# Four projection blocks loaded into the experts' space, and K of the first sequence gathered in two halves

## The chip, the cores and the metric

One Trainium2 chip, all eight cores, each with its own share of the batch and no communication between them. The metric is the device time of the slowest core, in microseconds; 209.63 is the median of three runs of the kernel before (209.37 to 209.92).

## What is computed

A batch of 32 sequences of 32 tokens with 512 channels in fp32; a core has 4 sequences, that is T = 128 tokens. Four residual layers follow one another:

```
x = x + (x @ B[adapter].T) @ A[adapter].T                        # L0, rank 16
x = x + x @ weight[expert].T                                      # L1, a 512x512 expert per sequence
x = x + x @ W.T + 0.5 * (x @ lora_A[label]) @ lora_B.T            # L2, rank 32
q, k, v = x @ Wq.T, x @ Wk.T, x @ Wv.T                            # L3: 32 query heads, 8 key heads, 128 wide
q, k = rope(rmsnorm(q)), rope(rmsnorm(k))
k_all, v_all = concat(cache pages of the sequence, new keys/values)   # 512 + 32 keys
x = x + softmax(q @ k_all.T * scale, masked beyond the length) @ v_all @ Wo.T
```

## The kernel before, in words

**Engines and order.** The order of the work on each engine is written out by hand, one function per engine, with semaphores between them. L0 to L2 run first and leave the tokens, transposed, in `x3_t`. L3's weights are 20 blocks of 128 partitions by 2048 fp32 (BW, L37), which is 1.05 MB each. Blocks 0 and 1 are K, 2 and 3 are V, 4 to 11 are Q, and 12 to 19 are the output projection. TensorE calls `project(m)` (L838) once per block 0 to 11, four products of 512 columns each (a product shows as two MATMUL records, so a block shows as eight), all at the line of the helper `mm`, L779. Between or amid the blocks it transposes the rotated K and Q of an earlier block (`turn_qk`, L873). Behind block 9 comes `turn_k(0)` (L892), the first transposes of the cached keys of sequence 0; blocks 10 and 11 stand between the first attention steps. From there 32 units (4 sequences by 8 key heads) of scores, softmax and values follow, then the output product.

**Space.** `w_in` is a ring of four blocks. Block m lies in slot m % 4. The experts' weights `w_exp` (32 KB a partition) lie where the cache buffers of sequence 1, `k_buf1` and `v_buf1`, come later. TensorE's products on `w_exp` are done when `l1_done` is raised.

**SyncE (SP) issues the blocks** in a loop (L277 to L294). Blocks 0 to 3 are asked for right behind L2's weight `w2`. A later block waits until the block four places earlier has been used:

```
                old = m - WRING
                if 0 <= old < NPRO:
                    sp.wait_ge(proj_done, old + 1)
                sp.dma_start(w_in[:, m % WRING], a["l3_w"][m]).then_inc(w_ready[m % WRING], 16)
```

Ahead of block 7 two small transfers (L275) put the new values of sequences 0 and 1, 131 KB each, beside the cached ones; they wait for ScalarE's copies of V.

**GpSimd (POOL) gathers** the cached keys and values with indirect DMAs (L306). Keys of sequence 0 come in four gathers of 0.52 MB, one token row of 4 KB for each of 128 partitions. The four wait for blocks 0, 3, 4 and 5 to have landed, so that they don't get ahead of them. After them POOL waits for the new keys' low halves, places new keys for units 0 and 1 (L339, L340), then does the second half of RoPE for blocks 4 and later (L251, L252), and between these issues the gathers of V of sequence 0, and K and V of sequence 1.

The other sequences' K are gathered whole, V likewise, each with 16 KB a partition (2.1 MB).

**Names that the change and the prediction touch:** `w_in`, `w_exp`, `w_ready`, `k0_idx` (rows of the gathers, computed on VectorE at L562), `k_in`, `load_new_values`, `project`, `turn_k`, `split_high_ahead` (POOL) and `split_high` (ScalarE), which wait for blocks of the output projection.

Of the kernel before, what the change touches and what calls it, by code (L numbers as in the profile page):

```python
# [14 lines left out]
I32 = mybir.dt.int32  # L15
ALU = mybir.AluOpType
# [7 lines left out]
KC = DM // P  # L24
HD = 128
HALF = HD // 2
HQ, HK = 32, 8
REP = HQ // HK
PAGES, PSIZE, NPP = 64, 32, 16
# [4 lines left out]
VCH = L // P  # L34
KB, VB, QB, OB = 2, 2, 8, 8
NPRO = KB + VB + QB
BW = KC * 512  # L37
UNITS = B * HK
WRING = 4
# [38 lines left out]
def build(nc, a, out):  # L78
    with ExitStack() as ctx:
        def sb(name, shape, dt=F32):  # L80
            return ctx.enter_context(nc.sbuf_tensor(name, [P] + shape, dt))

        def sem(name):
            return ctx.enter_context(nc.semaphore(name))

        x_t, x3_t = sb("x_t", [KC, T]), sb("x3_t", [KC, T])
# [3 lines left out]
        ids = sb("ids", [T_N], I32)  # L90
        e_idx = sb("e_idx", [B], I32)
        kv_idx = sb("kv_idx", [B], I32)
        k0_idx = sb("k0_idx", [VCH], I32)
        len_b = sb("len_b", [B])
        mask0, mask2, mask24 = sb("mask0", [B]), sb("mask2", [B]), sb("mask24", [B])
        pos = sb("pos", [1])
# [20 lines left out]
        def place(name, shape, dt=F32):  # L117
            t = nc.alloc_sbuf_tensor_at(name, [P] + shape, dt, offset=at[0])
            size = mybir.dt.size(dt)
            for n in shape:  # L120
                size *= n
            at[0] += -(-size // 32) * 32
            return t
# [30 lines left out]
        at[0] = second  # L154
        w_exp = place("w_exp", [B, KC, DM])
        assert at[0] <= caches_end

        ps = ctx.enter_context(nc.psum_tensor("ps", [P, 8, 512], F32))

# [18 lines left out]
        v_in = [sem(f"v_in{b}") for b in range(B)]  # L178
        vn_in = [sem(f"vn_in{b}") for b in range(B)]
        w_ready = [sem(f"w_ready{r}") for r in range(WRING)]  # L180
        out_stored = sem("out_stored")
        setup, idx_ready, masks_ready = sem("setup"), sem("idx_ready"), sem("masks_ready")
        rad_ready, sin_ready, tables_ready = sem("rad_ready"), sem("sin_ready"), sem("tables_ready")
# [26 lines left out]
        def chunk(c):  # L210
            return slice(512 * c, 512 * (c + 1))
# [9 lines left out]

        def seqs(ap):
            return ap.rearrange("p (b t) -> p b t", t=S)

        def unit(ap, s):

# [28 lines left out]
        @block.sync  # L255
        def _(sp):
            sp.dma_start(ids[:], a["ids"]).then_inc(ids_in, 16)
            sp.dma_start(x_t[:], a["x_t"]).then_inc(x_in, 16)
            sp.dma_start(w0b[:], a["l0_b"]).then_inc(w0b_in, 16)
            sp.dma_start(w0a[:], a["l0_a"]).then_inc(w0a_in, 16)  # L260

            sp.dma_start(w2b[0:R2], a["l2_b"]).then_inc(w2b_in, 16)
            sp.dma_start(w2a[:], a["l2_a"]).then_inc(w2a_in, 16)
            sp.dma_start(norm_w[:], a["norms"]).then_inc(norm_in, 16)

            sp.wait_ge(exp_in[0], 16 * B)
            sp.dma_start(w2[:], a["l2_w"]).then_inc(w2_in, 16)

            def load_new_values(b):
                sp.wait_ge(v_copied, VB)  # L270
                sp.wait_ge(v_padded, b % 2 + 1)
                if b >= 2:

                    sp.wait_ge(pv_done, HK * (b - 1))
                sp.dma_start(v_buf[b % 2][0:S, VCH], v_tok[S * b:S * (b + 1)]).then_inc(vn_in[b], 16)  # L275

            for m in range(NPRO + OB):  # L277
                if m == KB + VB + 3:
                    load_new_values(0)
                    load_new_values(1)  # L280
                elif NPRO <= m < NPRO + WRING:

                    sp.wait_ge(pv_done, (HK // 2, 2 * HK - 4, SPLIT_FROM - 3, SPLIT_FROM - 1)[m - NPRO])
                old = m - WRING
                if 0 <= old < NPRO:

                    sp.wait_ge(proj_done, old + 1)
                elif old >= NPRO:

                    for c in range(KC * (old - NPRO + 1) - 2, KC * (old - NPRO + 1)):  # L290
                        w_low_ready(sp, c)
                sp.dma_start(w_in[:, m % WRING], a["l3_w"][m]).then_inc(w_ready[m % WRING], 16)  # L292
                if m in (NPRO, NPRO + 1):
                    load_new_values(m - NPRO + 2)  # L294

            for h in range(2):
                cols = slice(DM // 2 * h, DM // 2 * (h + 1))
                sp.wait_ge(y_copied, h + 1)
                sp.dma_start(out[:, cols], out_sb[:, cols]).then_inc(out_stored, 16)
            sp.wait_ge(out_stored, 32)  # L300
# [3 lines left out]
        def _(pool):  # L304
            def gather(dst, table, rows, done):
                pool.indirect_dma_start(dst, None, table, bass.IndirectOffsetOnAxis(rows, 0)).then_inc(done, 16)  # L306
# [10 lines left out]
            def gather_keys(b):  # L317
                gather(k_buf[b][:].rearrange("p c n -> p (c n)"), a["k_rows"], kv_idx[:, b:b + 1], k_in[b])
# [4 lines left out]
            def split_high_ahead(c):  # L323

                q, part = c // KC, c % KC
                if c == 0:

                    pool.wait_ge(kt_done, HK)
                if part == 0:
                    pool.wait_ge(w_ready[q], 16 * (NPRO // WRING + 1))  # L330
                nc.gpsimd.tensor_copy(w_hi[:, q % 2, chunk(part)], w_in[:, (NPRO + q) % WRING, chunk(part)]).then_inc(w_hi_pool, 1)

            def place_new_keys(s):

                b, k = s // HK, s % HK
                if s >= 2:

                    pool.wait_ge(s_done, s - 1)
                nc.gpsimd.tensor_copy(k_hi[:, s % 2, L:KEYS], kn_hi[:, k, seq(b)])  # L339
                nc.gpsimd.tensor_copy(k_lo[:, s % 2, L:KEYS], kn_lo[:, k, seq(b)]).then_inc(kn_placed, 1)  # L340
# [3 lines left out]
            nc.gpsimd.memset(v_buf[1][:, VCH], 0.0).then_inc(v_padded, 1)  # L344

            pool.wait_ge(idx_ready, 3)
            for c, (ring, blocks) in enumerate(((0, 1), (3, 1), (0, 2), (1, 2))):

                pool.wait_ge(w_ready[ring], 16 * blocks)
                gather(k_buf[0][:, c], a["k_tokens"], k0_idx[:, c:c + 1], k_in[0])  # L350
            pool.wait_ge(kn_lo_done, KB)
            place_new_keys(0)
            place_new_keys(1)
            for n in range(4, KB + QB):
# [4 lines left out]
                elif n == 8:  # L359
                    place_new_keys(2)  # L360
            place_new_keys(3)
            gather_keys(1)
            place_new_keys(4)
            gather_values(1)
# [29 lines left out]
        def _(act):  # L394
# [86 lines left out]
            def split_high(c):  # L481

                q, part = c // KC, c % KC
                m = NPRO + q
                if part == 0:
                    act.wait_ge(w_ready[m % WRING], 16 * (m // WRING + 1))
                    if q >= 2:

                        act.wait_ge(y_done, q - 1)
                nc.scalar.copy(w_hi[:, q % 2, chunk(part)], w_in[:, m % WRING, chunk(part)]).then_inc(w_hi_done, 1)  # L490
# [46 lines left out]
        def _(dve):  # L537
# [20 lines left out]
            dve.wait_ge(idx_ready, 2)  # L558


            for c in range(VCH):
                ins = nc.vector.tensor_scalar(k0_idx[:, c:c + 1], kv_idx[:, 0:1], float(VCH), float(c), ALU.mult, ALU.add)  # L562
            ins.then_inc(idx_ready, 1)

            dve.wait_ge(const_in, 16)
# [211 lines left out]
        def _(pe):  # L777
            def mm(o, lhsT, rhs, start, stop):
                return nc.tensor.matmul(o, lhsT, rhs, start=start, stop=stop)  # L779
# [56 lines left out]


            def project(m, amid=None):  # L838
                pe.wait_ge(w_ready[m % WRING], 16 * (m // WRING + 1))
                old = max((o for o in range(m) if PROJ[o] == PROJ[m]), default=None)  # L840
                if old is not None:

                    if KB <= old < KB + VB:
                        pe.wait_ge(v_copied, old - KB + 1)
                    else:
                        pe.wait_ge(roped, (old if old < KB else old - VB) + 1)
                for kc in range(KC):
                    if m == 0 and kc % 2 == 0:
                        pe.wait_ge(l2_added, kc // 2 + 1)
                    if kc == 2 and amid:  # L850
                        amid()
                    ins = mm(ps[:, PROJ[m]], x3_t[:, kc], w_in[:, m % WRING, chunk(kc)], kc == 0, kc == KC - 1)
                ins.then_inc(proj_done, 1)

            def add_residual():
# [20 lines left out]
            def turn_k(s):  # L876

                b, k = s // HK, s % HK
                if k == 0:
                    pe.wait_ge(k_in[b], 16 * (VCH if b == 0 else 1))  # L880
                if s == 0:

                    pe.wait_ge(roped, KB + 3)
                elif s < 4:
                    pe.wait_ge(k_lo_done, s)
                elif s == 4:

                    pe.wait_ge(roped, KB + QB)
                else:
                    pe.wait_ge(k_lo_done, s - 1)  # L890
                for c in range(VCH):
                    ins = nc.tensor.transpose(ps[:, KT_BANK[s], tile(c)], k_buf[b][:, c, tile(k)], ident)  # L892
                ins.then_inc(kt_done, 1)
# [160 lines left out]
```

## Time and profile before

| | |
|---|---|
| median of three runs | 209.63 us (209.37 to 209.92) |
| profiled execution: its own time | 211.39 us |
| profiled execution: span of its slowest core (core 4) | 209.6 us |
| spans of all cores | 203.6 to 209.6 us |
| PE busy | 183.8 us, 88% of the span |
| VectorE, ScalarE, GpSimd busy | 129.6, 115.4, 61.6 us |
| DMA | 45.41 MB, mean 217 GB/s |

The span runs from the first to the last instruction of a core; the execution's own time is 1.8 us longer than the span of its slowest core. PE's share of busy time is an average over stages that have different limits: ahead of 20 us it mostly waits for the experts' gathers, from 33 to 77 us it works on projection blocks, and then on attention. The page covers the slowest core; single cores are asked about as well, since they differ mainly in the stage of the projection blocks.

### The profile page before, as it was taken

The page shows a single profiled execution, that of the slowest core. Times are in us where ns is not written, and L with a number is a line of the kernel's source. Part 1 is how long each engine was busy: PE and PEld are TensorE (multiplying, and loading weights), DVE is VectorE, ACT ScalarE, POOL GpSimd, SP SyncE. Part 2 cuts the span into 40 slices and gives each one's busy share as a digit, 9 for nine tenths or more (in the row PEclk, how much of TensorE's full clock was granted, in tenths as well). Part 3 has the DMA queues.
Part 4 walks back from the last instruction along what each step waited for, and adds up shares of the span by engine and source line. Part 5 has one row for each costly group of instructions (what it writes and reads, how often), then busy time and mean ns, then how long its engine had stood idle before and what let it go on. Part 6 is the DMA issues. An engine that isn't in the chain of part 4 may idle for free.

```text
span 209.6 us, 3464 instructions; the slowest of 8 cores (203.6 to 209.6 us)
## 1 busy us (share of the span) xinstructions
PE 183.8 (88%) x1156; PEld 150.4 (72%) x1156; DVE 129.6 (62%) x344; ACT 115.4 (55%) x307; POOL 61.6 (29%) x121
## 2 busy tenths in 40 slices
PE   3611999979869999959999999999999899999994
PEld 3510286434324446649899999999999899999993
DVE  2060050650693699888877677877777988337770
ACT  2005100612751567766775877777777676547761
POOL 4750101013012242353310324125221894002220
PEclk9999999999996999999999999999999999999999
DMA  5999999999999607207999693946425444202801
GB/s 111 300 321 319 243 297 314 300 366 317 288 383 331 231 11 288 113 2 244 306 324 324 238 378 75 360 191 219 210 52 180 175 161 142 103 0 83 317 0 50
DMA packets 7056, 45.41 MB, mean 217 GB/s; under 512 B 992, under 2 KB 1504, under 8 KB 3456
## 3 DMA queue, kind: packets, MB, share of 16 engines
q1 hardware_dynamic: 4416, 24.13, 35.2%
q0 software_dynamic: 2480, 20.97, 28.9%
q8 instruction: 9, 0.15, 0.3%
q10 hardware_dynamic: 144, 0.10, 0.2%
q14 instruction: 7, 0.06, 0.1%
HBM read 44.41 MB, written 0.26 MB: 213 GB/s over the span
## 4 chain that ended last, share of the span: by engine, by line
PE 62%; DMA 24%; DVE 4%; issue 3%; ACT 3%; SPq 2%; POOL 1%; ACTq 0%; DVEq 0%
PE ps L779 48%; DMA w_in<-in_l_w 17%; PE ps L920 8%; DMA w_exp<-in_l_w,e_idx 6%; PE ps L892 5%; PE ps L873 2%; POOL w_exp L306 1%; DVE sm L682 1%; SPq L292 1%; DMA ids<-in_ids 1%; DVE pr L694 1%; ACT k_hi L455 1%; ACT sq_out L426 1%; DVE k_lo L718 1%; SPq L275 1%
## 5 line engine op out<-in xcount | busy, mean ns | idle before, releaser
L779 PE MATMUL ps<-w_in,x_t 128*128 128x512 f32 x96 | 45.1, 610 | 4.2 <-DMA w_in<-in_l_w 4.2
L779 PE MATMUL ps<-pt,v_buf 128*128 128x128 f32 x320 | 41.0, 275 | 0.0
L779 PEld LDWEIGHTS ps<-pt,v_buf 128*128 128x128 f32 x320 | 38.2, 192 | 0.2 <-issue 0.2
L779 PEld LDWEIGHTS ps<-w_in,x_t 128*128 128x128 f32 x96 | 17.5, 195 | 23.3 <-issue 16.7
L718 DVE TENSOR_TENSOR k_lo<-ps,k_hi 128x512 fp32r<-128x512 f32 x32 | 22.1, 690 | 16.5 <-ACT k_hi L455 15.8
L473 ACT COPY pt<-ps 128x640 f32<-128x640 f32 x32 | 22.1, 692 | 11.9 <-PE ps L920 11.9
L426 ACT ACTIVATE sq_out<-ps 128x128 f32<-128x128 f32 x40 | 11.1, 278 | 24.3 <-PE ps L779 23.4
L464 ACT ACTIVATE pr<-sm,sm_min 128x544 f32<-128x544 f32 x32 | 24.1, 752 | 0.4 <-DVE sm_min L682 0.4
L779 PE MATMUL ps<-k_hi,qo_hi 128*128 128x288 f32 x64 | 21.7, 339 | 2.8 <-DVE k_lo L718 2.8
L920 PE MATMUL ps<-consts_sb,pr 128*128 128x128 f32 x160 | 22.9, 274 | 0.5 <-DVE pr L694 0.5
L682 DVE CUSTOM_DVE_ANT_0 sm<-ps,mask 128x544 f32<-128x544 f32 x32 | 22.9, 715 | 0.5 <-issue 0.5
L245 POOL TENSOR_TENSOR w_lo<-w_in,w_hi 128x512 fp32r<-128x512 f32 x11 | 15.2, 1393 | 25.8 <-ACT w_hi L490 25.0
L339 POOL CAST k_hi<-kn_hi 128x32 fp32r<-128x32 f32 x32 | 7.0, 219 | 49.7 <-PE ps L779 41.1
L694 DVE TENSOR_SCALAR pr<-pr,row_inv 128x544 f32<-128x544 f32 x32 | 19.7, 616 | 1.1
L920 PEld LDWEIGHTS ps<-consts_sb,pr 128*128 128x128 f32 x160 | 18.1, 140 | 1.4 <-DVE pr L694 0.9
L892 PE MATMUL ps<-consts_sb,k_buf 128*128 128x128 f32 x128 | 19.1, 273 | 0.0
L455 ACT CAST k_hi<-ps 128x512 fp32r<-128x512 f32 x32 | 18.3, 573 | 0.9 <-PE ps L892 0.9
L779 PE MATMUL ps<-k_lo,qo_hi 128*128 128x288 f32 x64 | 18.5, 289 | 0.0
L779 PE MATMUL ps<-k_hi,qo_lo 128*128 128x288 f32 x64 | 18.4, 287 | 0.0
L479 ACT CAST qo_hi<-ps 128x128 fp32r<-128x128 f32 x32 | 8.5, 266 | 15.1 <-PE ps L779 15.1
L245 DVE TENSOR_TENSOR w_lo<-w_in,w_hi 128x512 fp32r<-128x512 f32 x21 | 13.4, 693 | 3.6 <-ACT w_hi L490 3.6
L892 PEld LDWEIGHTS ps<-consts_sb,k_buf 128*128 128x128 f32 x128 | 15.0, 141 | 0.6 <-issue 0.5
(100 smaller groups left out, 306.5 us busy)
## 6 DMA issues: line engine op xcount, KB each, us to landing
w_in<-in_l_w SPq DMA_DIRECT2D x20, 1024.0 KB, 10.2
w<-in_l_w SPq DMA_DIRECT2D x1, 1024.0 KB, 7.3
v_buf<-v_tok SPq DMA_DIRECT2D x4, 128.0 KB, 5.5
w2a<-in_l_a SPq DMA_DIRECT2D x1, 320.0 KB
x_t<-in_x_t SPq DMA_DIRECT2D x1, 256.0 KB
w0b<-in_l_b SPq DMA_DIRECT2D x1, 256.0 KB, 5.0
w0a<-in_l_a SPq DMA_DIRECT2D x1, 256.0 KB
out<-r_out SPq DMA_DIRECT2D x2, 128.0 KB, 1.8
```

The costliest lines, as they stand in the source:

```text
L245: ops.tensor_tensor(w_lo[:, q % 2, chunk(part)], w_in[:, (NPRO + q) % WRING, chunk(part)], w_hi[:, q % 2, chunk(part)].bitcast(F32), ALU.s ...
L426: nc.scalar.activation(sq_out[:], ps[:, PROJ[m], tile(h)], ACT.Square, accum_out=stat[:, n % 2, SQ, h:h + 1]).then_inc(sq_done, 1)
L455: nc.scalar.copy(k_hi[:, s % 2, 0:L], ps[:, KT_BANK[s]]).then_inc(k_hi_done, 1)
L464: nc.scalar.activation(pr[:, s % 2, 0:KEYS], sm[:, s % 2], ACT.Exp, bias=sm_min[:, s % 2:s % 2 + 1], scale=-1.0, accum_out=row_sum[:, s % ...
L473: nc.scalar.copy(pt[:, s % 2], ps[:, PT_A:PT_B + 1].rearrange("p b n -> p (b n)")[:, 0:KPAD]).then_inc(pt_copied, 1)
L479: nc.scalar.copy(unit(qo_hi, s), ps[:, O_BANK, 0:P]).then_inc(o_hi_done, 1)
L682: nc.vector.tensor_tensor_reduce(out=sm[:, p], in0=ps[:, 0:2].rearrange("p b n -> p (b n)")[:, SC:SC + KEYS], in1=mask[:, b % 2], scale=-S ...
L694: nc.vector.tensor_scalar(pr[:, p, 0:KEYS], pr[:, p, 0:KEYS], row_inv[:, p:p + 1], None, ALU.mult).then_inc(p_normed, 1)
L718: nc.vector.tensor_tensor(k_lo[:, s % 2, 0:L], ps[:, KT_BANK[s]], k_hi[:, s % 2, 0:L].bitcast(F32), ALU.subtract).then_inc(k_lo_done, 1)
L779: return nc.tensor.matmul(o, lhsT, rhs, start=start, stop=stop)
L892: ins = nc.tensor.transpose(ps[:, KT_BANK[s], tile(c)], k_buf[b][:, c, tile(k)], ident)
L920: ins = nc.tensor.transpose(o, pr[:, s % 2, tile(c)], ident)
```

## The change

It does five things.

1. A second buffer of four blocks, `w_more`, lies where `w_exp` lay. Projection blocks 4 to 7 go there instead of into the ring's slots 0 to 3, and have semaphores of their own. Blocks 8 to 11 then take the ring's slots for the second time.
2. SP asks for blocks 4 to 7 as soon as `l1_done` is raised, with no wait for a used block. Block 8 waits for block 0 to have been used, and so on to block 11, which waits for block 3.
3. The new values of sequences 0 and 1 are loaded behind block 11's request, no longer ahead of block 7's.
4. K of sequence 0 comes in two gathers of 1.05 MB, of 8 KB a partition, instead of four. They wait for blocks 4 and 6 to have landed.
5. POOL's gather of K of sequence 1, whose buffer now shares space with `w_more`, first waits until eight blocks have been used.

```diff
-        k0_idx = sb("k0_idx", [VCH], I32)
+        k0_idx = sb("k0_idx", [2], I32)
...
+        at[0] = second
+        w_more = place("w_more", [WRING, BW])
+        assert at[0] <= caches_end
...
+        def block_home(m):
+            return w_more[:, m - WRING] if WRING <= m < 2 * WRING else w_in[:, m % WRING]
+
+        def block_ready(m):
+            if WRING <= m < 2 * WRING:
+                return more_ready[m - WRING], 16
+            return w_ready[m % WRING], 16 * max(m // WRING, 1)
...
             for m in range(NPRO + OB):
-                if m == KB + VB + 3:
-                    load_new_values(0)
-                    load_new_values(1)
+                if m == WRING:
+                    sp.wait_ge(l1_done, 1)
                 elif NPRO <= m < NPRO + WRING:
                     sp.wait_ge(pv_done, (HK // 2, 2 * HK - 4, SPLIT_FROM - 3, SPLIT_FROM - 1)[m - NPRO])
-                old = m - WRING
+                old = m - (WRING if m >= NPRO else 2 * WRING)
                 if 0 <= old < NPRO:
                     sp.wait_ge(proj_done, old + 1)
...
-                sp.dma_start(w_in[:, m % WRING], a["l3_w"][m]).then_inc(w_ready[m % WRING], 16)
+                sp.dma_start(block_home(m), a["l3_w"][m]).then_inc(block_ready(m)[0], 16)
+                if m == NPRO - 1:
+                    load_new_values(0)
+                    load_new_values(1)
...
-            for c, (ring, blocks) in enumerate(((0, 1), (3, 1), (0, 2), (1, 2))):
-                pool.wait_ge(w_ready[ring], 16 * blocks)
-                gather(k_buf[0][:, c], a["k_tokens"], k0_idx[:, c:c + 1], k_in[0])
+            for h, m in enumerate((KB + VB, KB + VB + 2)):
+                pool.wait_ge(*block_ready(m))
+                gather(k_buf[0][:, 2 * h:2 * h + 2].rearrange("p c n -> p (c n)"), a["k_pairs"], k0_idx[:, h:h + 1], k_in[0])
...
             place_new_keys(3)
+            pool.wait_ge(proj_done, 2 * WRING)
             gather_keys(1)
...
-            for c in range(VCH):
-                ins = nc.vector.tensor_scalar(k0_idx[:, c:c + 1], kv_idx[:, 0:1], float(VCH), float(c), ALU.mult, ALU.add)
+            for h in range(2):
+                ins = nc.vector.tensor_scalar(k0_idx[:, h:h + 1], kv_idx[:, 0:1], 2.0, float(h), ALU.mult, ALU.add)
...
-                    ins = mm(ps[:, PROJ[m]], x3_t[:, kc], w_in[:, m % WRING, chunk(kc)], kc == 0, kc == KC - 1)
+                    ins = mm(ps[:, PROJ[m]], x3_t[:, kc], block_home(m)[:, chunk(kc)], kc == 0, kc == KC - 1)
```

All waits on `w_ready` go through `block_ready(m)`, and `turn_k(0)` waits for two gathers instead of four.

## Rows read from the trace of the kernel before

**Rows 1.** Spans and granted clock of three of the eight cores

```profile
core 4: 209.6 us, clock 0.992
...
core 6: 206.3 us, clock 1.000
core 7: 203.6 us, clock 1.000
```

**Rows 2.** Waits of PE on core 4: total us, times, longest

```profile
PE ps L779 <- DMA w_in<-in_l_w: 4.2, 3, 2.3
```

**Rows 3.** PE's timeline, core 4: start, us, what, idle before it

```profile
32.98 10.46 PE L779 MATMUL ps<-w_in,x_t 128*128 128x512 f32 x24
44.71 3.70 PE L779 MATMUL ps<-w_in,x_t 128*128 128x512 f32 x8 [1.26 <-DMA w_in<-in_l_w]
...
56.78 1.98 PE L779 MATMUL ps<-w_in,x_t 128*128 128x512 f32 x4 [0.62 <-DMA w_in<-in_l_w]
...
63.19 2.56 PE L779 MATMUL ps<-w_in,x_t 128*128 128x512 f32 x4 [2.27 <-DMA w_in<-in_l_w]
...
76.76 0.60 PE L892 MATMUL ps<-consts_sb,k_buf 128*128 128x128 f32 x4
```

**Rows 4.** PE's timeline, core 6: blocks 0 and 7, first transposes of K

```profile
33.82 13.90 PE L779 MATMUL ps<-w_in,x_t 128*128 128x512 f32 x32
...
61.56 1.98 PE L779 MATMUL ps<-w_in,x_t 128*128 128x512 f32 x4 [1.76 <-DMA w_in<-in_l_w]
...
73.45 0.60 PE L892 MATMUL ps<-consts_sb,k_buf 128*128 128x128 f32 x4
```

**Rows 5.** PE's timeline, core 7: blocks 0, 7 and 8, first transposes of K

```profile
32.63 13.90 PE L779 MATMUL ps<-w_in,x_t 128*128 128x512 f32 x32
...
58.84 1.98 PE L779 MATMUL ps<-w_in,x_t 128*128 128x512 f32 x4 [0.22 <-DMA w_in<-in_l_w]
...
61.09 3.60 PE L779 MATMUL ps<-w_in,x_t 128*128 128x512 f32 x8
...
70.79 0.60 PE L892 MATMUL ps<-consts_sb,k_buf 128*128 128x128 f32 x4
```

**Rows 6.** Windows, core 4: stretch, length, busy (x) per engine, PEclk, DMA share, GB/s

```profile
20.00:31.20 11.20, 10.22 (x77) 5.63 (x78) 2.86 (x14) 0.65 (x2) 0.95 (x1) 1.00 0.96 279
...
20.00:57.00 37.00, 34.13 (x149) 17.27 (x150) 12.75 (x44) 9.46 (x41) 4.75 (x5) 1.00 0.99 304
57.00:61.00 4.00, 3.92 (x12) 1.61 (x11) 3.88 (x12) 1.86 (x8) 1.01 (x4) 1.00 1.03 411
61.00:65.00 4.00, 1.81 (x4) 0.91 (x5) 2.94 (x7) 1.93 (x10) 0.91 (x3) 0.93 0.98 312
65.00:70.00 5.00, 5.00 (x12) 2.48 (x11) 1.77 (x5) 1.47 (x6) 0.53 (x1) 0.71 0.68 246
```

**Rows 7.** The same windows, core 6

```profile
20.00:57.00 37.00, 36.11 (x152) 17.88 (x147) 13.40 (x46) 10.12 (x44) 4.75 (x5) 1.00 0.96 301
57.00:61.00 4.00, 2.76 (x9) 1.07 (x8) 3.88 (x12) 2.26 (x10) 1.04 (x4) 1.00 1.02 414
61.00:65.00 4.00, 3.44 (x11) 1.83 (x12) 2.71 (x6) 1.47 (x6) 1.41 (x2) 1.00 0.98 340
```

**Rows 8.** SP's timeline, core 4: the first blocks' requests, and block 7's

```profile
20.34 23.46 SPq L292 DMA_DIRECT2D w_in<-in_l_w  x7
49.06 1.19 SPq L275 DMA_DIRECT2D v_buf<-v_tok  x2
50.30 0.59 SPq L292 DMA_DIRECT2D w_in<-in_l_w  x1
```

**Rows 9.** POOL's timeline, core 4: three of the four gathers of K of sequence 0

```profile
31.30 0.96 POOL L306 DMA_INDIRECT k_buf<-in_k_tokens,k_idx  x1 [4.80 <-DMA w_in<-in_l_w]
44.92 0.95 POOL L306 DMA_INDIRECT k_buf<-in_k_tokens,k_idx  x1 [12.66 <-DMA w_in<-in_l_w]
...
50.46 0.95 POOL L306 DMA_INDIRECT k_buf<-in_k_tokens,k_idx  x1 [2.18 <-DMA w_in<-in_l_w]
```

**Rows 10.** The four gathers of Rows 9, from issue to landing, core 4

```profile
DMA to landing us min/median/max: 8.5/12.0/13.6
```

**Rows 11.** DMA queues of core 4 while a gather is in flight, 49.2 to 52.7 us

```profile
q0 software_dynamic: 185, 0.70, 72.1%
q1 hardware_dynamic: 54, 0.31, 25.6%
```

More of the change, by code:

```diff
@@ L180, in build @@
         w_ready = [sem(f"w_ready{r}") for r in range(WRING)]
+        more_ready = [sem(f"more_ready{r}") for r in range(WRING)]
         out_stored = sem("out_stored")
@@ L329, in split_high_ahead @@
                 if part == 0:
-                    pool.wait_ge(w_ready[q], 16 * (NPRO // WRING + 1))
+                    pool.wait_ge(*block_ready(NPRO + q))
                 nc.gpsimd.tensor_copy(w_hi[:, q % 2, chunk(part)], w_in[:, (NPRO + q) % WRING, chunk(part)]).then_inc(w_hi_pool, 1)
@@ L485, in split_high @@
                 if part == 0:
-                    act.wait_ge(w_ready[m % WRING], 16 * (m // WRING + 1))
+                    act.wait_ge(*block_ready(m))
                     if q >= 2:
@@ L838, in project @@
             def project(m, amid=None):
-                pe.wait_ge(w_ready[m % WRING], 16 * (m // WRING + 1))
+                pe.wait_ge(*block_ready(m))
                 old = max((o for o in range(m) if PROJ[o] == PROJ[m]), default=None)
@@ L879, in turn_k @@
                 if k == 0:
-                    pe.wait_ge(k_in[b], 16 * (VCH if b == 0 else 1))
+                    pe.wait_ge(k_in[b], 16 * (2 if b == 0 else 1))
                 if s == 0:
@@ L1044 @@
         per_core.append({"x_t": np.ascontiguousarray(fold(xs[own].reshape(T, DM))), "ids": ids})
-    shared["k_tokens"] = shared["k_rows"].reshape(PAGES * PSIZE, HK * HD)
+    shared["k_pairs"] = shared["k_rows"].reshape(PAGES * PSIZE // 2, 2 * HK * HD)
     nc = bacc.Bacc("TRN2", target_bir_lowering=False, num_devices=1)
```

## The prediction

> **What bounds the kernel now.** I read the span of every core first, because the metric is the slowest one. Core 4 takes 209.6 us, core 7 only 203.6, and core 4 alone shows a granted clock below 1 [rows 1]. Then I looked for where they part. From the first transposes of cached K to the end, core 4 takes 209.6 - 76.76 = 132.8 us, core 6 206.3 - 73.45 = 132.8, core 7 203.6 - 70.79 = 132.8 [rows 1, 3, 4, 5]. So attention and output are the same everywhere, and the spread is made ahead of them. From block 0's first product to those transposes core 7 takes 38.2 us with one wait of 0.22, core 6 takes 39.6 with one of 1.76: without the wait both take 37.9 [rows 4, 5]. Core 4 takes 43.8, of which 4.2 are waits for blocks 3, 6 and 7 [rows 2, 3]. The 1.7 that is left is the clock: 0.93 and 0.71 of full speed in the stretches around and behind the longest wait, 1.00 ahead of it [rows 6]. Hence the formula used below: end = start of block 0 + 37.9 + 132.8 + waits for blocks (+ 1.7 where the clock falls).
>
> The profiled execution took 211.39, its core 4's span and 1.8 us around it. The median of the runs, 209.63, is 1.8 less, about the price of the clock's fall. I take the median as a run whose slowest core has some 4 us of waits and no fall, and add 1.8 to a span to compare with it. A measurement of this kernel can tell about 0.3%, 0.6 us.
>
> **Why a block is late.** Block 7 is asked for at 50.30, behind the two transfers of new values [rows 8], though the DMA engines have been full all the time: share 0.99 from 20 to 57 us, 1.03 and 0.98 after [rows 6]. So a request made earlier brings no more bytes in total. What can change is whose bytes come first. When block 7 landed, the four gathers of K (2.10 MB) and the new values (0.26) had come too, or nearly (asked for by 50.46, up to 13.6 us under way), though K is needed only at the first transposes, 11.9 us behind block 7's landing on core 6 and 13.6 on core 4 [rows 3, 4, 9, 10].
>
> **A ledger of bytes.** Core 4 gets 37 x 0.304 = 11.25 MB from 20 to 57 us, 12.89 by 61, 14.14 by 65 [rows 6]; core 6 gets 11.14, 12.80 and 14.16 [rows 7]. A block is 1.05 MB, w2 another 1.05. To the bytes that stand ahead of a landing comes an allowance: the experts' rest, and what is under way behind the block when its last byte arrives. Block 0 landed just ahead of POOL's gather at 31.30 [rows 9], when 11.2 x 0.279 = 3.12 MB had come for 2.10 asked: 1.0 [rows 6]. Block 7 of core 6 landed at 61.56 with 12.99 MB come, for nine units of 1.05, K and new values, 11.80: 1.2 [rows 4, 7]. On core 4, 13.57 against 11.80: 1.8 [rows 3, 6]. I take 1.2, the middle one and the only one of an undisturbed core at this place, and keep 1.0 and 1.8.
>
> **The change, part by part.**
> 1. Blocks 4 to 7 are asked for at about 25.5 us, when the experts' products end, and 8 to 11 from about 36.5 on (core 4 ends block 0 at 32.98 + 8 x 0.43). Behind w2 and blocks 0 to 3 they only queue. Block 0's start depends on L2 and keeps its time. Block 3's wait on core 4 goes: the first gather of K no longer runs beside it.
> 2. New values, 0.26 MB, go behind block 11. The first product that reads them (`values(0)`) stands behind the scores of unit 3, long after the first transposes, so they are covered; without that cover 0.26 MB cost 0.8 us at 312 GB/s.
> 3. K in two halves. Each of POOL's gathers takes 0.95 us [rows 9]; two go, on an engine that waits between them, as do two index computations on VectorE at the start: nothing. The first half is asked for when block 4 lands, (6.29 + 1.2) / 0.304 behind 20 = 44.6. The gather of 44.92 moved its bytes mainly from 49.2 on, so the half starts near 49.5 and holds up nothing until block 6.
> 4. SP waits for `l1_done` with nothing behind it but blocks; later it waits for a used block with only blocks and new values behind. Nothing on another queue is held. POOL's new wait for eight blocks ahead of K of sequence 1 is met, since three new-key placements ahead of it need scores that follow block 10: nothing.
>
> When does PE want the blocks? Block 7 is wanted 26.0 after block 0's start (core 7: 58.84 - 32.63 - 0.22), block 8 at 30.0 (61.09 + 4 x 0.43 - 0.22 - 32.63), block 9 about 34.1, K at 37.9 [rows 5].
> - Block 6: 8.39 + 0.4 of K + 1.2 = 10.0 MB, 52.9 us, wanted at 54.5 on core 4.
> - Block 7: 9.44 + the first half + 0.2 of the second + 1.2 = 11.9 MB, come at 58.6 on core 4 (wanted 59.0) and 58.8 on core 6 (wanted 59.8). No wait.
> - Block 8: the second half is asked for at about 54, and by row it takes most of the engines once it moves: a gather's queue had 0.70 MB against the blocks' 0.31 [rows 11]. I put it wholly ahead of block 8: 10.49 + 2.10 + 1.2 = 13.8 MB. Core 4: 61 + 0.91 / 0.312 = 63.9, wanted 63.0, a wait of 0.9. Core 6: 63.9 against 63.8, 0.1.
> - Block 9 one unit later, 67.3 against 67.1 plus the 0.9 already lost: no wait. K is in by then, wanted at 70.9.
>
> Sum: core 4: 32.98 + 37.9 + 132.8 + 0.9 = 204.6. Core 6: 33.82 + 170.7 + 0.1 = 204.6. With 1.8 around it **206.4**, forecast 206.5; that is 4.9 under the profiled execution and 3.1 under the median. Bounds: allowance 1.0 gives no wait but core 6's start, 206.3; allowance 1.8 gives block 8 of core 4 at 65.8, a wait of 2.8, 208.3.
>
> One stretch of the ledger runs at 411 GB/s on core 4 and 414 on core 6, four us long [rows 6, 7]. The Trainium skill, HBM Reference, Specifications (TRN2), has each core of a pair at about 358 when both stream. The trace exceeds that here, so the row decides; by the page that stretch would bring 1.43 MB, block 8 would wait 1.6 and the time be 207.1.
>
> **Rivals.**
> *The shortage moves to block 8.* The engines are full, the bytes are the same, and they come no sooner; block 7 is served at block 8's cost. For it: share 0.99 [rows 6], and core 4's allowance of 1.8. Against it: core 6's 1.2, and 2.10 MB of K that used to land ahead of need. Time 208.3 by the bound above. The Trainium skill, DMA: Bandwidth & Descriptors, Issuing engines are not separate DMA queues, says that requests of all engines end on the same 16 DMA engines and interleave; by that rule, the trace agrees. Chance 0.18.
> *The clock falls again.* It did on core 4, after three waits, and not on core 6 after one of 1.76 [rows 1, 3, 4, 6]. 206.4 + 1.7 = 208.1. Chance 0.08.
> *The second half of K is late.* A quarter of K took up to 13.6 us [rows 10]; twice the bytes at 0.70 MB in 3.5 us add 2.6, so about 54 + 16.2 = 70.2, with K wanted at 70.9. If it takes 18 us instead, the first transposes wait 1.1 us: 207.5. Chance 0.05.
> *Slower: delivery falls.* All eight cores now keep deep queues from 25 us on, and share the memory. In the first 11 us of the stage, with gathers and blocks mixed, core 4 got 279 GB/s, 8% under 304 [rows 6]. At 10% less throughout, core 4 has 10.1, 11.6 and 12.7 MB by 57, 61 and 65, block 8 lands at 68.8, waits 5.8, and the time is 211.3. It decides from about 7% (a wait of 4.2, as today). Against it: the engines are as full today. Chance 0.11.
>
> **How the numbers follow.** The forecast's own case has 0.58, with 205.6 (a run whose latest core starts 0.5 us earlier, less the spread of 0.3) to 207.6. The range reaches over the three middle cases to 209.2; out of it are the slower case, a fall of the clock on top of a moved shortage (210.0), and a little at the low end. Faster by over 0.3%, under 209.0: 0.58 and most of the 0.31 of the middle cases less what adds up in them, 0.81; within 0.3%: 0.09, the middle cases in combination; slower: 0.10.
>
> **What would show it.** Block 7's wait gone on all cores; a wait under 1.5 us for block 8 on some; first transposes 37.9 to 39 us behind block 0; 132.8 behind them unchanged; the DMA share still near 1 from 20 to 61 with the same GB/s within 3%; granted clock 1.00. Wrong: block 8 or 9 waits over 2.5 us, `turn_k(0)` waits on the gather, the bytes by 57 us are under 10.6 MB, or the stretch behind the first transposes grows because V of sequence 0 lands beside blocks 10 and 11.

## The result, and the profile after

The changed kernel takes 206.85 us (median of five runs, before 209.63): ratio 0.985 with a 95% interval of 0.980 to 0.990. Two repetitions gave 0.9856 (0.9828 to 0.9885) and 0.9842 (0.9805 to 0.9879). Now and then an execution of either kernel runs some 10% longer at a lower granted clock on part of the chip (here one of the five, 230.11 us): the ratios leave such executions out, the medians in us count them, which raises a median by at most 0.3 us. The forecast was 206.5, in a range of 205.6 to 209.2. The profiled execution took 206.04, and the span of its slowest core is 204.2, so again 1.8 us lie around the span.

The cores, each with its span and clock (compare [rows 1]):

```profile
core 4: 203.7 us, clock 1.000
core 5: 204.2 us, clock 1.000
core 6: 203.9 us, clock 1.000
core 7: 204.1 us, clock 1.000
```

PE's timeline on cores 4, 6 and 7 after the change, in this order: block 0's start and the first transposes of cached K, and on core 7 between them block 8, the only wait for a block on any of the eight cores (compare [rows 3, 4, 5]):

```profile
32.66 13.90 PE L798 MATMUL ps<-w_in,x_t 128*128 128x512 f32 x32
...
70.83 0.60 PE L911 MATMUL ps<-consts_sb,k_buf 128*128 128x128 f32 x4
...
32.83 13.90 PE L798 MATMUL ps<-w_in,x_t 128*128 128x512 f32 x32
...
70.99 0.60 PE L911 MATMUL ps<-consts_sb,k_buf 128*128 128x128 f32 x4
...
33.05 13.90 PE L798 MATMUL ps<-w_in,x_t 128*128 128x512 f32 x32
...
63.40 1.98 PE L798 MATMUL ps<-w_in,x_t 128*128 128x512 f32 x4 [0.26 <-DMA w_in<-in_l_w]
...
71.25 0.60 PE L911 MATMUL ps<-consts_sb,k_buf 128*128 128x128 f32 x4
```

Block 0 to the first transposes takes 38.2 us on all eight cores, where it took 38.2 to 43.8. Behind them it is 203.7 - 70.83 = 132.9 on core 4 and 132.9 on core 6, as before. So the gain lies where it was forecast. Where no block is late, TensorE waits once or twice for 0.25 us on VectorE's rotated values (`r_out`); in the waits of PE on core 6, from 33 to 71 us, these are the only line:

```profile
PE ps L892 <- DVE r_out L679: 0.5, 2, 0.3
```

Windows of core 4 and, below the dots, of core 6, to be held against [rows 6, 7]: the last column is GB/s.

```profile
20.00:57.00 37.00, 35.86 (x157) 18.43 (x157) 14.50 (x49) 10.73 (x47) 2.86 (x3) 1.00 0.97 316
57.00:61.00 4.00, 3.98 (x13) 1.76 (x12) 3.88 (x12) 2.53 (x11) 1.04 (x4) 1.00 1.00 326
61.00:65.00 4.00, 3.93 (x11) 1.39 (x10) 3.84 (x10) 2.57 (x11) 1.41 (x2) 1.00 0.97 342
...
20.00:57.00 37.00, 35.86 (x157) 18.33 (x150) 14.33 (x49) 10.68 (x46) 2.86 (x3) 1.00 1.00 321
57.00:61.00 4.00, 3.98 (x13) 1.72 (x13) 3.88 (x11) 2.56 (x11) 1.04 (x4) 1.00 0.97 317
```

Here is something that the prediction did not have. By 57 us core 6 now has 37 x 0.321 = 11.9 MB where it had 11.1, and core 4 has 11.7 where it had 11.2. The share of busy DMA engines rose from 0.96 to 1.00 on core 6, but fell from 0.99 to 0.97 on core 4, so a higher share is not what brings the bytes there. The peak of 411 to 414 GB/s in 57 to 61 is gone. Over all eight cores the mean rate in 45 to 57 us rose from 303 to 343 GB/s, at a share of 1.00 and 0.99. With the peak gone, a part of this is lost again: from 20 to 61 us a core gets 13.4 MB as a mean of the eight, where it got 13.1, and core 4 gets 13.0, where it got 12.9.

POOL's two gathers of K, core 4, and their times to landing (compare [rows 9, 10]):

```profile
44.73 0.96 POOL L324 DMA_INDIRECT k_buf<-in_k_pairs,k_idx  x1 [18.55 <-DMA w_more<-in_l_w]
50.13 0.95 POOL L324 DMA_INDIRECT k_buf<-in_k_pairs,k_idx  x1 [4.44 <-DMA w_more<-in_l_w]
```

```profile
DMA to landing us min/median/max: 12.4/12.6/12.8
```

Block 4 lands at 44.7, as the ledger had it (44.6). Block 6 lands at 50.1, 2.8 us earlier than the ledger's 52.9. The second half of K is in by 50.1 + 12.8 = 62.9, eight us ahead of its use.

### The profile page after: what moved, and what is told of

Same layout as the page of the kernel before. It is cut to its first block, busy times and chain, and to the rows that moved or that the text cites. A ratio compares the mean times of both kernels' runs of the same rounds, so it can differ in the third digit from the quotient of the medians.

```text
span 204.2 us, 3460 instructions; the slowest of 8 cores (202.6 to 204.2 us)
## 1 busy us (share of the span) xinstructions
PE 183.0 (90%) x1156; PEld 150.0 (73%) x1156; DVE 129.1 (63%) x342; ACT 115.4 (56%) x307; POOL 59.6 (29%) x119
## 4 chain that ended last, share of the span: by engine, by line
PE 58%; DVE 6%; ACT 2%; issue 2%; ACTq 0%; DVEq 0%
PE ps L798 44%; PE ps L939 8%; PE ps L911 5%; PE ps L892 1%; DVE sm L701 1%; DVE r_out L679 1%; DVE pr L713 1%; ACT k_hi L474 1%; ACT sq_out L445 1%; DVE k_lo L737 1%; DVE qo_lo L725 1%; DVE r_cos L655 1%; ACT pr L483 0%; DVE stat L667 0%; DVE r_sin L655 0%
## 5 line engine op out<-in xcount | busy, mean ns | idle before, releaser
L798 PEld LDWEIGHTS ps<-pt,v_buf 128*128 128x128 f32 x320 | 38.2, 192 | 0.2 <-issue 0.2
L492 ACT COPY pt<-ps 128x640 f32<-128x640 f32 x32 | 22.2, 692 | 11.9 <-PE ps L939 11.9
L798 PE MATMUL ps<-w_in,x_t 128*128 128x512 f32 x64 | 28.8, 592 | 0.0
L445 ACT ACTIVATE sq_out<-ps 128x128 f32<-128x128 f32 x40 | 11.1, 278 | 23.6 <-PE ps L798 22.7
L798 PEld LDWEIGHTS ps<-w_in,x_t 128*128 128x128 f32 x64 | 11.6, 190 | 12.0 <-issue 12.0
## 6 DMA issues: line engine op xcount, KB each, us to landing
v_buf<-v_tok SPq DMA_DIRECT2D x4, 128.0 KB, 13.1
```

Source lines behind the costliest of these rows:

```text
L445: nc.scalar.activation(sq_out[:], ps[:, PROJ[m], tile(h)], ACT.Square, accum_out=stat[:, n % 2, SQ, h:h + 1]).then_inc(sq_done, 1)
L492: nc.scalar.copy(pt[:, s % 2], ps[:, PT_A:PT_B + 1].rearrange("p b n -> p (b n)")[:, 0:KPAD]).then_inc(pt_copied, 1)
```

## Experiments

All ratios are against the kernel before, timed beside the runs on the same chip. There are three groups, each on a chip of its own. The first also had the changed kernel, and its 206.7 us is what the other three are held against (before: 209.88).

```
a_after        0.9856 (0.9828 to 0.9885)   206.70
a_k_as_before  0.9911 (0.9880 to 0.9941)   207.80
a_order_only   0.9891 (0.9864 to 0.9917)   207.42
a_values_only  0.9907 (0.9872 to 0.9943)   207.66
```

**The changed kernel itself.** 

> The changed kernel itself, as the measure for the other three of this call. Both theories: 206.9 us, 1.3% under the kernel before; no wait of PE for a block over 0.5 us on any core, block 0 to the first transposes of cached K in 38.0 to 38.4 us.

It came out so, at 206.7: no core waits for a block, and all eight take 38.2 us from block 0 to the first transposes.

**K as before, the rest as changed.** The row indices and `turn_k(0)`'s wait for four gathers come back with it.

```diff
-            for h, m in enumerate((KB + VB, KB + VB + 2)):
+            for c, m in enumerate((0, 3, 4, 5)):
                 pool.wait_ge(*block_ready(m))
-                gather(k_buf[0][:, 2 * h:2 * h + 2].rearrange("p c n -> p (c n)"), a["k_pairs"], k0_idx[:, h:h + 1], k_in[0])
+                gather(k_buf[0][:, c], a["k_tokens"], k0_idx[:, c:c + 1], k_in[0])
```

> The changed kernel with K of sequence 0 again in four gathers of 0.52 MB, asked for when blocks 0, 3, 4 and 5 have landed; blocks 4 to 7 stay in the experts' space and are asked for early, new values stay behind block 11. Theory A (the DMA engines are full, so only the order of the bytes counts): all 2.10 MB of K come ahead of block 7 again, which needs 9.44 + 2.10 + 1.2 = 12.7 MB and lands at about 60.2 us on a core that wants it at 58.7; waits of 1 to 1.5 us on most cores, 207.7 to 208.4 us. Theory B (blocks were late because they were asked for late): no waits, 206.9 us.

207.8, at the lower end of theory A's range; theory B's "no waits" is wrong. On three cores a block in the second buffer (6 or 7) is late again, though it was asked for at 25 us. PE on core 3, block 7:

```profile
59.87 1.98 PE L798 MATMUL ps<-w_more,x_t 128*128 128x512 f32 x4 [1.54 <-DMA w_more<-in_l_w]
```

Six of eight cores wait for block 6, 7 or 8, two of them for 1.5 us and the others for at most 0.8 at a block, where theory A had 1 to 1.5 on most. An early request alone does not serve a block when 2.10 MB of K go past it.

**Late requests, new order.** The gathers of halves, their row indices and the wait for two of them are the changed kernel's; only the gates are shown.

```diff
-                if m == KB + VB + 3:
-                    load_new_values(0)
-                    load_new_values(1)
...
+                if m == NPRO - 1:
+                    load_new_values(0)
+                    load_new_values(1)
...
-            for c, (ring, blocks) in enumerate(((0, 1), (3, 1), (0, 2), (1, 2))):
+            for h, (ring, blocks) in enumerate(((0, 2), (2, 2))):
```

> The kernel before, its blocks in the ring of four and asked for as late as before, with K in two halves asked for when blocks 4 and 6 have landed, and new values behind block 11. Theory A: the order of the bytes is nearly that of the changed kernel, so nearly its time: 206.9 to 207.4 us, waits for a block under 0.6 us. Theory B: block 7 is still asked for only when block 3 is used, near 48 us, and stays late: 208.8 to 209.6 us.

207.42, 0.35% over the changed kernel. Block 7 is in time on all cores, which theory A had right and theory B wrong. But block 8 is late on seven cores, by up to 1.47 us of wait, more than A's 0.6. Core 7 of this run:

```profile
65.14 1.98 PE L779 MATMUL ps<-w_in,x_t 128*128 128x512 f32 x4 [1.47 <-DMA w_in<-in_l_w]
```

Its windows show why, first this run, then the changed kernel of the same group, both core 7:

```profile
20.00:45.00 25.00, 24.11 (x119) 12.57 (x112) 9.29 (x35) 5.21 (x23) 1.54 (x2) 1.00 0.93 292
45.00:57.00 12.00, 11.93 (x34) 5.34 (x32) 4.31 (x12) 5.16 (x22) 1.33 (x2) 1.00 0.99 304
```

```profile
20.00:45.00 25.00, 24.11 (x123) 12.96 (x116) 9.71 (x35) 5.19 (x23) 2.40 (x2) 1.00 1.00 334
45.00:57.00 12.00, 11.75 (x37) 5.64 (x36) 5.35 (x15) 6.09 (x24) 0.95 (x1) 1.00 0.98 339
```

With at most four blocks asked for, 292 and 304 GB/s arrive; with eight, 334 and 339. Over all cores the means are 300 and 316 against 320 and 340. In the second window the DMA share is the same to 0.01, so the engines give more while equally busy. In the first it is not: 0.94 against 0.98 as a mean of the cores, so by the share some 4 of the 7% are engines that were idle. Early requests do bring more bytes, 8.0 + 4.1 = 12.1 MB by 57 us instead of 7.5 + 3.8 = 11.3, which theory A, and the prediction, had denied. K and the new values are placed alike in the two kernels, so the number of blocks asked for is what differs. Why a longer queue raises the rate of busy engines stays open.

**Only the new values moved.** The first half of the diff above, alone.

> The kernel before with one thing changed: the new values of sequences 0 and 1 are loaded behind block 11's request. Theory A: 0.26 MB fewer ahead of block 7, at 0.31 MB a us 0.8 us off its wait: 208.8 us, and block 8 has K ahead of it as before. Theory B: block 7 is asked for 1.2 us earlier (SP issues no transfers ahead of it), 208.4 us. The two are close here; the run sizes this part of the change.

207.66: two thirds of the whole gain, 2.2 of 3.2 us (by the intervals, about 0.4 to 0.9 of it), and more than either number. A part of the 2.2 us is the clock. In seven of the kernel before's ten executions here that the ratio rests on, the slowest core shows a granted clock of 0.992 or less; with the values moved, no core of six executions shows less than 0.998. Taking 1.7 us, the price of a fall in the prediction's rows, off every core with such a clock would bring the kernel before's slowest core from 208.05 to about 207.2 us, against 205.85 with the values moved. By this estimate some 0.9 us are clock and some 1.3 us waits, still more than the bytes' 0.8. Two later runs are about this.

Side by side, with means of the eight cores (GB/s in 45 to 57 us, MB come from 20 to 61 us; the first line's are from the profile of the kernel before above):

| kernel | us | GB/s | MB |
|---|---|---|---|
| before | 209.88 | 303 | 13.1 |
| new values behind block 11 | 207.66 | 322 | 12.9 |
| and K in late halves | 207.42 | 316 | 12.6 |
| new values behind block 11, and eight blocks asked for | 207.80 | 333 | 13.2 |
| all three (the change) | 206.70 | 340 | 13.4 |

Two things can be read from it. The time does not follow the total of bytes: moving the values brings fewer by 61 us, and the kernel is faster, since the urgent ones come first. And neither the late halves of K nor the second buffer adds anything clear of noise to the moved values when it comes alone (the three intervals overlap); the last 0.7 to 1.1 us came only with both.

The second group ran on a chip where the kernel before took 211.98, and without the changed kernel beside it; so its four runs are compared with each other.

```
b_values_on_act  0.9785 (0.9750 to 0.9820)   207.46
b_hbm_on_act     0.9949 (0.9916 to 0.9983)   210.91
b_k_early        0.9870 (0.9817 to 0.9923)   209.42
b_quarters       0.9825 (0.9782 to 0.9869)   208.51
```

**New values at their old time, from ScalarE's queue; and the same bytes from HBM.** In the first run SP's two loads are gone, in the second they stay behind block 11 and the two additional loads have `spare` as their destination.

```diff
             store_qk(0)
+            act.wait_ge(v_copied, VB)
+            act.wait_ge(v_padded, 2)
+            for b in range(2):
+                act.dma_start(v_buf[b][0:S, VCH], v_tok[S * b:S * (b + 1)]).then_inc(vn_in[b], 16)
```

> The changed kernel with the new values of sequences 0 and 1 issued from ScalarE's own DMA queue as soon as V is copied, near 49 us, so that their 0.26 MB run beside block 6 to 8 and not behind block 11. Theory C (these small on-chip copies into 32 partitions hold up the blocks far beyond their bytes): the pattern of the kernel before comes back, under 320 GB/s in 45 to 57 us and about 400 in 57 to 61, and waits of 1.5 to 2.5 us for block 7 or 8: 208.2 to 209.2 us. Theory A (they cost their bytes, 0.26 / 0.34 = 0.8 us, of which block 8's margin takes a part): waits of at most 0.8 us, 206.8 to 207.4 us.

> The changed kernel with the new values where the change puts them, and two additional loads of 0.13 MB each from HBM into unused space, 1 KB for each of 128 partitions, issued from ScalarE's queue at the same place as in the run before. The same bytes as the new values, but not between partitions on the chip. Theory C: no low stretch and no peak of the rate, 206.8 to 207.2 us, over 1 us less than the run before. Theory A: the same time as the run before, within 0.4 us.

The peak came back, 386 GB/s in 57 to 61 us as a mean of the cores, but waits are at most 0.67 us, on three cores, and 45 to 57 us has no low stretch (332 GB/s). So the peak marks these copies, and is no cost by itself; theory A's time is nearer, though 207.46 lies just above its range. The second run turned out against both theories: 3.45 us more than the first. Core 4, windows of 53 to 61 us, of the first run and then the second:

```profile
53.00:61.00 8.00, 7.75 (x23) 3.21 (x22) 7.75 (x22) 4.80 (x22) 1.04 (x4) 1.00 1.02 348
```

```profile
53.00:61.00 8.00, 7.27 (x20) 3.03 (x19) 7.75 (x22) 4.80 (x22) 1.97 (x5) 1.00 0.96 258
```

and what PE then waits for on core 4 of the second:

```profile
67.12 3.58 PE L807 MATMUL ps<-w_in,x_t 128*128 128x512 f32 x4 [3.57 <-DMA w_in<-in_l_w]
```

The second run's 0.26 MB come from HBM in 256 pieces of 1 KB, where the first run's are 64 copies of 4 KB on the chip. Core 4 is the hardest hit; as a mean of the eight cores the rate is 285 GB/s, against 350 in the first run (its peak lies in this window) and 334 in the next run below, which has no additional transfers here. PE on core 4 waits 3.57 us for block 8. On the three cores with single waits of 2.1 to 3.6 us the granted clock is 0.992, and beyond their waits they took some 1.7 us more; a fourth, with 1.8 us, shows 0.998 and no such loss. So part of the 3.45 us is the clock.

**K asked for earlier.**

```diff
-            for h, m in enumerate((KB + VB, KB + VB + 2)):
+            for h, m in enumerate((0, 3)):
```

> The changed kernel with its two halves of K asked for when blocks 0 and 3 have landed, near 31 and 40 us, instead of 4 and 6. Nothing else moves. Theory A (order of bytes): K's 2.10 MB come ahead of block 6, which then needs 11.7 MB, lands near 56 us and is wanted near 54.4: waits of 1 to 2 us for block 5, 6 or 7, 207.8 to 208.7 us. Theory B (early requests alone did it): 206.7 us.

All eight cores wait for block 6, by 0.3 to 1.5 us, and four of them for block 3 before it; those of cores 2 and 4 for block 6 are below. The time is 0.9% over the best of this group, and 209.42 lies above theory A's 207.8 to 208.7. Theory A holds on the order: the requests are as early as in the changed kernel, and the waits are back. Of the 1.96 us a part is not this: block 0 also started at 35.2 us on core 2 and 34.9 on core 6, later than in all other runs (31.6 to 34.5), for a reason that was not tried.

```profile
58.78 1.98 PE L798 MATMUL ps<-w_more,x_t 128*128 128x512 f32 x4 [1.52 <-DMA w_more<-in_l_w]
...
58.00 1.98 PE L798 MATMUL ps<-w_more,x_t 128*128 128x512 f32 x4 [1.16 <-DMA w_more<-in_l_w]
```

**K in quarters at the halves' places.** The gathers, their row indices and `turn_k(0)`'s wait are those of the kernel before; only the gates are shown.

```diff
-            for h, m in enumerate((KB + VB, KB + VB + 2)):
+            for c, m in enumerate((4, 4, 6, 6)):
```

> The changed kernel with K in four gathers of 4 KB a partition, two of them asked for when block 4 has landed and two when block 6 has. Theory D (the rate of 340 GB/s in 45 to 57 us, against 303 before, comes from the wider rows of the gathers): the rate falls to 305 to 315 and block 8 waits 1 to 1.5 us: 207.8 us. Theory E (it comes from the deeper queue of blocks, and the new values' absence): 330 to 340 GB/s, waits under 0.5 us, 206.7 to 207.0 us.

Both theories miss the point. The rate in 45 to 57 us is 323 GB/s as a mean of the cores, between the two theories and below the 339 of the run before on the same chip, so the wider rows carry a part of the higher rate, besides the deeper queue. The blocks are in time, but K is not, on four of eight cores. Core 7, the first transposes:

```profile
73.73 0.66 PE L911 MATMUL ps<-consts_sb,k_buf 128*128 128x128 f32 x4 [2.63 <-DMA k_buf<-in_k_tokens,k_idx]
```

DMA queues of core 7 from 50 to 62 us (packets, MB, share), q0 the gathers and q1 the blocks; first the quarters, then the changed kernel:

```profile
q1 hardware_dynamic: 347, 2.53, 61.2%
q0 software_dynamic: 342, 1.27, 33.6%
```

```profile
q0 software_dynamic: 265, 2.00, 52.3%
q1 hardware_dynamic: 274, 2.00, 46.6%
```

Both times the two queues moved the same number of pieces (the profile's packets), to 4%, whatever their size: 342 to 347 and 265 to 274. With rows of 4 KB this holds on all eight cores over this stretch, to 6%; with rows of 8 KB on the four whose gathers last until 62 us, and on core 0, where K is in by 60, in 50 to 53 us too (79 to 82). Rows of 4 KB give K a third of the bytes, rows of 8 KB half. The Trainium skill, DMA: Bandwidth & Descriptors, Queues, rings and completion order, has each DMA engine go round the queues that have work, packet by packet; the trace agrees, in that the two counts are equal while both queues have work. So the rows of 8 KB are what lets K be asked for late.

The third group, with the changed kernel as its measure (before: 209.75):

```
c_after       0.9842 (0.9805 to 0.9879)   206.70
c_before_act  0.9932 (0.9887 to 0.9976)   208.72
c_hbm_wide    0.9855 (0.9816 to 0.9894)   207.01
c_k_late      0.9849 (0.9808 to 0.9890)   206.77
```

> The changed kernel once more, as the measure for the three others of this call, since another chip can differ: 1.4% under the kernel before, with no wait of PE for a block over 0.5 us.

It came out so.

**The kernel before, new values from ScalarE's queue.** SP's two loads ahead of block 7 go out, the five lines above go in.

> The kernel before with one thing changed: the new values of sequences 0 and 1 go out at the same time as before, near 49 us, but from ScalarE's DMA queue, so that block 7 no longer stands behind them in SP's. Theory F (the 0.9% that moving them behind block 11 brought came from block 7's place in SP's queue, asked for later and behind 64 slow on-chip copies): 0.8 to 1.0% under the kernel before, block 7 waits under 1 us. Theory G (it came from the values' traffic beside the blocks): within 0.3% of the kernel before, block 7 waits 1 to 2.5 us on most cores.

0.68% less, between the theories and nearer to F. All cores wait for a block, most for block 7, by 0.2 to 0.8 us for that one. Core 5, the slowest, waits longest in all, for blocks 6 and 7:

```profile
57.19 1.98 PE L780 MATMUL ps<-w_in,x_t 128*128 128x512 f32 x4 [1.31 <-DMA w_in<-in_l_w]
...
62.17 1.98 PE L780 MATMUL ps<-w_in,x_t 128*128 128x512 f32 x4 [0.84 <-DMA w_in<-in_l_w]
```

That no core waits over 1 us for block 7 is also F's sign, not G's. The queues of core 4 from 49 to 53 us fit this; first the kernel before (q0 the gathers, q1 blocks and copies), then this run, with the copies in a queue q10 of their own:

```profile
q0 software_dynamic: 212, 0.81, 69.9%
q1 hardware_dynamic: 65, 0.40, 28.0%
```

```profile
q1 hardware_dynamic: 114, 0.80, 56.9%
q0 software_dynamic: 108, 0.42, 36.6%
q10 hardware_dynamic: 21, 0.07, 4.3%
```

With the copies in it, SP's queue moved fewer pieces than the gathers' (on six of eight cores), and 0.60 MB as a mean of the cores, copies included; without them it moved 0.75 MB of blocks. That block 7 is also asked for later there is a part of F and not told apart from the copies' slowness. So block 7's place behind these copies in one queue is a large part of what moving them brought, and their traffic beside the blocks perhaps the rest; the intervals (0.989 to 0.998 and 0.987 to 0.994) overlap, and the split stays open.

**The additional bytes in 64 pieces of 4 KB.**

```diff
-                act.dma_start(spare[:, 256 * b:256 * (b + 1)], a["l3_w"][0][:, 256 * b:256 * (b + 1)]).then_inc(spare_in, 16)
+                act.dma_start(spare[S * b:S * (b + 1)], a["l3_w"][0][S * b:S * (b + 1), 0:1024]).then_inc(spare_in, 16)
```

> The changed kernel with two additional loads of 0.13 MB from HBM on ScalarE's queue near 49 us, as in the earlier run with 256 pieces of 1 KB, but now as 64 pieces of 4 KB in 32 partitions each. Theory H (a piece costs a turn of its DMA engine beside blocks and gathers, so the number of pieces counts, not the bytes): a quarter of the turns, no fall of the rate under 310 GB/s in 53 to 61 us, waits under 0.8 us, at most 0.3% over the changed kernel. Theory A (bytes count): as much as the run with 1 KB pieces, whose block 8 waited 1 to 4 us.

207.01, 0.13% over the changed kernel, as theory H had it in time; the waits are at most 0.88 us (core 4), just over H's bound. Its rate in 53 to 61 us on core 4 is

```profile
53.00:61.00 8.00, 7.74 (x23) 3.32 (x22) 7.75 (x22) 4.80 (x22) 1.04 (x4) 1.00 1.00 315
```

against 258 with pieces of 1 KB. As a mean of the cores it is 322 against 285, with 306 on the lowest core, a little under H's 310; the changed kernel of this group has 342. The two ran on different chips, so their times are not compared directly; the rates and the waits are.

**K asked for later.** Gates at blocks 5 and 7.

> The changed kernel with the halves of K asked for when blocks 5 and 7 have landed, about 3 and 5 us later, instead of 4 and 6. Theory A: block 8 gains what the second half no longer takes ahead of it, and K lands near 68 us, ahead of the need at 71: no waits at all, the time of the changed kernel to 0.2% less. Rival (the second half of K becomes late): the first transposes of K wait 0.5 to 2 us on some cores, 0.2 to 1% more.

Nothing moved: 206.77, no waits, 38.2 us on all cores. K was asked for at 47.6 and 53.2 on core 4 and took 12.5 us, in by 65.7 with its use at 71.6. The margins on both sides are wider than the changed kernel needs, so this version does not beat it, and no other run did.

## Why the prediction was right

*The formula.* Right: the gain is all ahead of the first transposes, and 132.8 stays. The term of 37.9 measured 38.2: VectorE's rotated values are late by 0.25 us, once or twice, when no block is. A wait for a block hides one of them, so 37.9 holds only for a core that waits for a block. Core 7 of the kernel before had a wait of this kind too, at 56.24 us, which the prediction did not list.

*What the median stands for.* This step failed. The prediction took the median before as a run with some 4 us of waits and no fall of the clock. Of the 38 executions of the kernel before that the three groups' ratios rest on, 30 have a slowest core with a granted clock of 0.992 or less. The usual run has a fall and shorter waits. The forecast did not suffer, since it was added up from the starts of block 0 and not from the median; but the change also removes a clock loss that the prediction did not count for the median.

*The order of the bytes.* Right, and the main thing. Block 7 is in time because less stands ahead of it; K at its old gates, or earlier, brings the waits back although the requests stay early.

*"A request made earlier brings no more bytes in total."* This step failed. The share of busy engines, 0.99, was read as all that the engines could give. With eight blocks asked for in place of four they gave 340 GB/s in 45 to 57 us and not 316, at the same share. The sign "the same GB/s within 3%" missed with it: 304 became 316 on core 4 up to 57 us, and 411 became 326 behind it. The two misses nearly cancel in the ledger of core 4 (12.9 MB by 61 us before, 13.0 after), which is luck: the prediction carried the peak of 411 over to a kernel that no longer has it. With the measured rates the ledger puts block 8 of core 4 at 63.3 instead of 63.9. It was in when core 4 began it at 62.69, so the rates explain only part of why the wait of 0.9 us did not come; at most 1.0 MB more had come than stood ahead of it, and the allowance was 1.2. On core 7, which alone waited (0.26), it was 1.3: block 8 landed at 63.4 (37 x 0.316 + 4 x 0.326 + 2.4 x 0.360 = 13.9 against 12.6).

*New values.* The step "behind block 11, covered" was right, but a price of 0.8 us was far too small: moving them alone gave 2.2, of which some 0.9 may be the clock. Where they stood ahead of block 7, they held back the block and its request, too.

*The second half of K.* The rival gave it until 70.2; it came at 62.9. The estimate took the old gathers' latency and added to it, but those came in rows of 4 KB and queued behind each other. With rows of 4 KB at the same places the rival came true, 2.6 us of wait. The prediction gave the width of the rows no part in this, so that K could come late at no cost was luck. Nor does a gather take "most of the engines once it moves": [rows 11] are a stretch in which the new values stood in the blocks' queue, and with rows of 8 KB and blocks alone the two had half each.

*The other rivals.* The shortage did not move to block 8, the granted clock is 1.000 on every core of the profile, and delivery rose where the slower case had it fall by 10%.

*The sum.* Core 4 was put at 204.6 and took 203.7, core 6 at 204.6 and took 203.9. Core 6 started block 0 a us earlier (32.8, not 33.8), by chance of that execution, the waits of 0.9 and 0.1 went, and VectorE took back 0.3. Over repeated executions the latest block 0 started at 33.3 to 34.3 us in the changed kernel; that start now sets the slowest core. The median of 206.85 is 0.35 over the forecast.

## What to carry to other kernels

Draw up a ledger of bytes for each thing that an engine waits for, and ask what stands ahead of it that is needed later; moving 0.26 MB behind the last urgent transfer gave more here than a second buffer. A full set of DMA engines by share of busy time is not a full rate: here eight blocks asked for gave more than four at the same share, so compare the GB/s of the same window. Between queues, count pieces and not bytes: rows of 8 KB carried a gather through beside large loads where rows of 4 KB did not, and 256 pieces of 1 KB cost far more than their size. And look at the granted clock of the slowest core in every execution before taking a median for a run without a fall.

## What was not expected of the hardware

Additional requests raised the rate at an unchanged DMA share (316 to 340 GB/s in 45 to 57 us, share 0.99 to 1.00). With 256 loads of 1 KB beside the blocks a core got 285 GB/s from 53 to 61 us as a mean of the eight, with the same bytes in 64 loads of 4 KB 322; without either it was 334 (K asked for earlier) and 342 (the changed kernel) on the same chips. Copies between partitions on the chip, 64 of 4 KB, came with a stretch of 386 to 413 GB/s as a mean of all cores some us later, in all three kernels that had them beside blocks 6 to 8 and in no other. The copies' own bytes are not the peak: on core 4 of the run with new values from ScalarE's queue, 0.25 of their 0.26 MB had come by 57 us. Why it comes is open.
